# Decay attention by head place: 32-row score blocks, four heads weighed in column groups, a finer stage order

### Which function is being tuned?

```python
x_n = _ln(x, ln1_w, ln1_b)
q = split(x_n @ q_w + q_b); k = split(x_n @ k_w + k_b); v = split(x_n @ v_w + v_b)   # (b, H, t, K)
phi_q = jax.nn.elu(q) + 1.0
phi_k = jax.nn.elu(k) + 1.0
lam = jnp.maximum(jax.nn.sigmoid(x_n @ dec_w + dec_b), LAM_MIN)     # one decay per head and token
v_ext = jnp.concatenate([v, ones], axis=-1)
# out_i = sum_j prod_{t in (min(i,j), max(i,j)]} lam_t * (phi_q_i . phi_k_j) v_j
out = _lion(phi_q, phi_k, v_ext, lam)
attn = out[..., :K] / jnp.maximum(out[..., K:], EPS)
x = residual + (attn @ o_w + o_b)
x2 = _ln(x, ln2_w, ln2_b)
x = x + (gelu(x2 @ f1_w + f1_b) @ f2_w + f2_b)
```

### What was edited?

Heads are taken by place: step i handles head 4 x (i mod 4) + i div 4, so that the four heads of a round lie in four different blocks of 32 channels. One mask then serves a round: groupmask keeps the round's head in every 32-row block. Scores are made for two heads at a time, each over its own 32 rows and into its own bank (0 and 1). The product of scores and decay goes into one of eight buffers instead of two (four are in the feed-forward's hidden tile, two in kf and kb). Weighing waits for all four heads of a round and then takes, chunk by chunk, the four heads in four column groups. Every round now uses bank 2. The norms are split into a part before GpSimd's inverse root and one behind it, GpSimd's root steps stand by themselves, and all planned times are new (the plan's length falls from 123.8 to 79.1 us).

```diff
-HEADS_FROM, HEAD_TIME = 33.7, 3.56
+HEADS_FROM, HEAD_TIME = 31.3, 1.7
 DONE = HEADS_FROM + HEAD_TIME * LH
-TIMES = DONE + 33.1
+TIMES = DONE + 20.6
...
-        absd, dec, at = two("absd", [P, 2, T]), two("dec", [P, 2, T]), two("at", [P, 2, T])
+        absd, dec, at_own = two("absd", [P, 2, T]), two("dec", [P, 2, T]), two("at", [P, 2, T])
+        at = [[hidden[p][:, n, :] for n in range(FC)] + [at_own[p][:, 0, :], at_own[p][:, 1, :]]
+              + [t[p][:].rearrange("p c h k -> p (c h k)") for t in (kf, kb)] for p in range(2)]
...
+        def head_of(i):
+
+            return LR * (i % LR) + i // LR
+
+        def head_time(i):
+
+            return HEADS_FROM + HEAD_TIME * i
+
+        def in_time(events):
+
+            return sorted(events, key=lambda event: event[0])
+
+        pe_heads = in_time([(head_time(i) - 2.0, "diff", i) for i in heads] + [(head_time(i) + 0.2, "scores", i) for i in heads[::2]]
+                           + [(head_time(LR * u) + (2.5 if u else 1.0), "inter", u) for u in rounds]
+                           + [(head_time(LR * u + LR) - 0.7, "intra", u) for u in rounds]
+                           + [(head_time(LR * u + LR) + 0.7, "turn", u) for u in rounds])
+        act_heads = in_time([(head_time(i) - 1.5, "decay", i) for i in heads] + [(head_time(LR * u + LR) - 0.1, "un", u) for u in rounds])
+        dve_heads = in_time([(head_time(LR * u) - 1.0, "mask", u) for u in rounds]
+                            + [(head_time(i) + (0.0 if i % 2 else 0.9), "at", i) for i in heads]
+                            + [(head_time(LR * u + LR) + 1.2, "attn", u) for u in rounds])
...
+            def s_rstd2(it, p):
+                inverse_root(it, p, "ln2")
+
             def s_hob(it, p):
-                inverse_root(it, p, "ln2")
                 gp.tensor_tensor(hob[p][:], h[p][:], rows[:, 1:2, :].broadcast_to([P, CH, D]), ALU.add).then_inc(G.sig(p, "hob"), 1)
...
+            def normed(it, p, tag, src, dst):
                 ve.wait_ge(G.sem[p], G.at(tag + "rstd", it))
...
-            def s_mask(i):
+            def mask(it, p, u):
+                if u == 0:
+                    ve.wait_ge(G.sem[p], G.at("phiq", it))
+                if u >= 2:
+                    ve.wait_ge(M.sem[p], M.at(f"scores{LR * (u - 1) - 2}", it))
+                ve.tensor_scalar(qm[p][:, u % 2, :], phiq[p][:], groupmask[:, u:u + 1], None, ALU.mult).then_inc(V.sig(p, f"mask{u}"), 1)
+
+            def weigh(it, p, i):
+                ve.wait_ge(M.sem[p], M.at(f"scores{i - i % 2}", it))
+                ve.wait_ge(S.sem[p], S.at(f"dec{i}", it))
+                if i >= 2 * LR:
+                    ve.wait_ge(M.sem[p], M.at(f"intra{i // LR - 2}", it))
+                ve.tensor_tensor(at[p][i % (2 * LR)], bank(p, i % 2), dec[p][:, i % 2, :], ALU.mult).then_inc(V.sig(p, f"at{i}"), 1)
+
+            def divide(it, p, u):
+
+                ve.wait_ge(M.sem[p], M.at(f"turn{u}", it))
+                turned = bank(p, 2).rearrange("p (c r w) -> p c r w", c=CH, r=LR)
+                ve.tensor_scalar(rden[p][:], turned[:, :, :, LK:LK + 1], LION_EPS, None, ALU.max).then_inc(V.sig(p, f"floor{u}"), 1)
+                ve.wait_ge(V.sem[p], V.at(f"floor{u}", it))
+                ve.reciprocal(rden[p][:], rden[p][:]).then_inc(V.sig(p, f"inv{u}"), 1)
+                ve.wait_ge(V.sem[p], V.at(f"inv{u}", it))
+                ve.tensor_tensor(attn[p][:, :, :, u], turned[:, :, :, 0:LK], rden[p][:].broadcast_to([P, CH, LR, LK]), ALU.mult).then_inc(V.sig(p, f"attn{u}"), 1)
+
+            def at_step(step, n):
                 def go(it, p):
-                    if i == 0:
-                        ve.wait_ge(G.sem[p], G.at("phiq", it))
-                    if i >= 2:
-                        ve.wait_ge(M.sem[p], M.at(f"scores{i - 2}", it))
-                    ve.tensor_scalar(qm[p][:, i % 2, :], phiq[p][:], headmask[:, i:i + 1], None, ALU.mult).then_inc(V.sig(p, f"mask{i}"), 1)
-                return go
-
-            def s_at(i):
-                def go(it, p):
-                    ve.wait_ge(M.sem[p], M.at(f"scores{i}", it))
-                    ve.wait_ge(S.sem[p], S.at(f"dec{i}", it))
-                    if i >= 2:
-                        ve.wait_ge(M.sem[p], M.at(f"intra{i - 2}", it))
-                    ve.tensor_tensor(at[p][:, i % 2, :], bank(p, 0), dec[p][:, i % 2, :], ALU.mult).then_inc(V.sig(p, f"at{i}"), 1)
-                return go
-
-            def s_attn(r):
-                def go(it, p):
-
-                    ve.wait_ge(M.sem[p], M.at(f"turn{r}", it))
-                    turned = bank(p, 1 + r % 2).rearrange("p (c g w) -> p c g w", c=CH, g=4)
-                    ve.tensor_scalar(rden[p][:], turned[:, :, :, LK:LK + 1], LION_EPS, None, ALU.max).then_inc(V.sig(p, f"floor{r}"), 1)
-                    ve.wait_ge(V.sem[p], V.at(f"floor{r}", it))
-                    ve.reciprocal(rden[p][:], rden[p][:]).then_inc(V.sig(p, f"inv{r}"), 1)
-                    ve.wait_ge(V.sem[p], V.at(f"inv{r}", it))
-                    ve.tensor_tensor(attn[p][:, :, r], turned[:, :, :, 0:LK], rden[p][:].broadcast_to([P, CH, 4, LK]), ALU.mult).then_inc(V.sig(p, f"attn{r}"), 1)
+                    step(it, p, n)
                 return go
...
+            ve.tensor_reduce(groupmask[:], headmask[:].rearrange("p (r u) -> p u r", r=LR), AX.X, ALU.add).then_inc(picks_ready, 1)
...
+            run(ve, [(3.8, s_ln1), (6.4, s_ln1out), (10.0, s_ln2), (12.7, s_ln2out), (15.8, s_tq), (16.6, s_tk), (17.4, s_zb), (17.7, s_vaug), (21.0, s_ll),
+                     (22.5, s_cum), (26.3, s_ktok), (28.4, s_states)]
+                + [(t, at_step(kinds[kind], i)) for t, kind, i in dve_heads]
+                + [(DONE + 4.1, s_x1), (DONE + 7.5, s_ln3out), (DONE + 16.5, s_y)])
 
...
+            def unturned(it, p, u):
+                ac.wait_ge(M.sem[p], M.at(f"intra{u}", it))
+                if u:
+                    ac.wait_ge(M.sem[p], M.at(f"turn{u - 1}", it))
+                ac.activation(un[p][:], bank(p, 2), ACT.Copy).then_inc(S.sig(p, f"un{u}"), 1)
...
             def diff(it, p, i):
 
+                h = head_of(i)
                 pe.wait_ge(S.sem[p], S.at(f"abs{i - 1}" if i else "etok", it))
                 for c in range(CH):
                     cs = slice(c * P, (c + 1) * P)
-                    pe.matmul(bank(p, 3)[:, cs], pick[:, i, :], cum3[p][:, cs], start=True, stop=False, skip_group_check=True)
-                    ins = pe.matmul(bank(p, 3)[:, cs], cum3[p][:, cs], unpick[:, i, :], start=False, stop=True, skip_group_check=True)
+                    pe.matmul(bank(p, 3)[:, cs], pick[:, h, :], cum3[p][:, cs], start=True, stop=False, skip_group_check=True)
+                    ins = pe.matmul(bank(p, 3)[:, cs], cum3[p][:, cs], unpick[:, h, :], start=False, stop=True, skip_group_check=True)
                 ins.then_inc(M.sig(p, f"diff{i}"), 1)
 
             def scores(it, p, i):
 
+                u = i // LR
                 pe.wait_ge(V.sem[p], V.at(f"at{i - 1}" if i else "r0", it))
-                pe.wait_ge(V.sem[p], V.at(f"mask{i}", it))
+                pe.wait_ge(V.sem[p], V.at(f"mask{u}", it))
                 for c in range(CH):
                     cs = slice(c * P, (c + 1) * P)
-                    ins = pe.matmul(bank(p, 0)[:, cs], phik[p][:, cs], qm[p][:, i % 2, cs], start=True, stop=True)
+                    for n in (i, i + 1):
+                        rs = slice(32 * (n % LR), 32 * (n % LR) + 32)
+                        ins = pe.matmul(bank(p, n % 2)[:, cs], phik[p][rs, cs], qm[p][rs, u % 2, cs], start=True, stop=True)
                 ins.then_inc(M.sig(p, f"scores{i}"), 1)
 
-            def inter(it, p, r):
+            def inter(it, p, u):
 
                 pe.wait_ge(G.sem[p], G.at("sp5", it))
 
-                pe.wait_ge(V.sem[p], V.at(f"attn{r - 2}" if r >= 2 else "r0", it))
+                pe.wait_ge(V.sem[p], V.at(f"attn{u - 1}" if u else "r0", it))
                 first = True
                 for c in range(CH):
                     cs = slice(c * P, (c + 1) * P)
                     for n, q in ([(c - 1, qf[p])] if c else []) + ([(3 + c, qb[p])] if c < CH - 1 else []):
-                        ins = pe.matmul(bank(p, 1 + r % 2)[:, cs], stp[p][:, n, r].rearrange("p g w -> p (g w)"), q[:, cs],
+                        ins = pe.matmul(bank(p, 2)[:, cs], stp[p][:, n, u].rearrange("p r w -> p (r w)"), q[:, cs],
                                         start=first, stop=False, skip_group_check=True)
                         first = False
-                ins.then_inc(M.sig(p, f"inter{r}"), 1)
-
-            def intra(it, p, i):
-                g = i % 4
-                pe.wait_ge(V.sem[p], V.at(f"at{i}", it))
+                ins.then_inc(M.sig(p, f"inter{u}"), 1)
+
+            def intra(it, p, u):
+
+                pe.wait_ge(V.sem[p], V.at(f"at{LR * u + LR - 1}", it))
                 for c in range(CH):
                     cs = slice(c * P, (c + 1) * P)
```

(84 more changed lines are left out.)

25 lines of the change are left out of this document (17 added, 8 removed).

### What did one profiled run look like?

How to read it: one execution, slowest core, us unless ns; L and a number is a source line. 1 busy time by engine, 2 the same in 40 slices (tenths; PEclk the granted TensorE clock), 3 DMA queues, 4 the chain that set the end, 5 groups by cost and what they waited for, 6 DMA issues and landing times.

```text
span 4280.1 us, 77772 instructions
## 1 busy us (share of the span) xinstructions
PE 3928.8 (92%) x25100; PEld 2041.2 (48%) x25100; DVE 3062.4 (72%) x6175; ACT 2673.2 (62%) x3330; POOL 1426.0 (33%) x1236
## 2 busy tenths in 40 slices
PE   5998989998983999999999999989999998999997
PEld 4777777777772333333333333333333333333332
DVE  4655555555542688888878888877888887888885
ACT  2444444444440477777667777766777766777775
POOL 2322222222213333333443333434333444333332
PEclk9999999999995699999989999989999998999998
DMA  1000000000003343344333443433334333334341
GB/s 26 8 15 8 8 15 8 15 8 8 15 4 68 46 61 61 55 61 69 60 61 55 62 61 58 68 62 57 56 60 61 61 67 62 59 56 61 56 60 31
DMA packets 159241, 191.58 MB, mean 45 GB/s; under 512 B 28384, under 2 KB 83296, under 8 KB 158832
## 3 DMA queue, kind: packets, MB, share of 16 engines
q1 hardware_dynamic: 158832, 186.32, 27.0%
HBM read 23.66 MB, written 8.44 MB: 7 GB/s over the span
## 4 chain that ended last, share of the span: by engine, by line
PE 49%; DVE 9%; issue 7%; POOL 2%; ACT 1%; DMA 0%; SPq 0%; DVEq 0%; POOLq 0%; ACTq 0%
PE b_ps L1335 21%; PE b_ps L1366 14%; DVE b_mx L1150 5%; PE b_ps L1317 3%; PE b_ps L1410 2%; PE b_ps L1404 2%; PE b_ps L1390 2%; PE b_ps L1418 2%; DVE b_nm L1158 1%; ACT b_nrows L1260 1%; PE b_ps L1374 1%; DVE b_hx L1133 0%; PE b_ps L1349 0%; DVE b_stats L1120 0%; DVE b_xi L1133 0%
## 5 line engine op out<-in xcount | busy, mean ns | idle before, releaser
L1150 DVE TENSOR_REDUCE b_mx<-b_ps 128x1 f32<-128x512 f32 x3072 | 1974.8, 685 | 488.6 <-PE b_ps L1335 461.0
L1228 ACT ACTIVATE b_prob<-b_ps 128x1024 f32<-128x1024 f32 x1536 | 1572.8, 1024 | 657.3 <-PE b_ps L1349 604.3
L1335 PE MATMUL b_ps<-b_kst,b_qst 48*128 48x512 f32 x3072 | 1293.7, 479 | 94.8 <-DVE b_mx L1150 61.6
L1349 PE MATMUL b_ps<-b_qst,b_kst 50*128 50x512 f32 x3072 | 1277.1, 474 | 0.0
L1335 PEld LDWEIGHTS b_ps<-b_kst,b_qst 48*128 48x128 f32 x3072 | 534.7, 190 | 1145.3 <-DVE b_mx L1150 1016.6
L1366 PE MATMUL b_ps<-b_prob,b_vaug 128*32 128x512 f32 x6144 | 848.1, 625 | 0.6 <-ACT b_prob L1228 0.6
L1349 PEld LDWEIGHTS b_ps<-b_qst,b_kst 50*128 50x128 f32 x3072 | 528.7, 189 | 11.2 <-issue 8.1
L1067 POOL TENSOR_TENSOR b_qp<-b_qf,b_splitter 128x512 f32<-128x512 f32 x96 | 99.9, 1041 | 1261.4 <-ACT b_qf L1244 1261.4
L475 DVE TENSOR_TENSOR a_at<-a_ps,a_dec 128x512 f32<-128x512 f32 x256 | 176.2, 688 | 336.2 <-ACT a_dec L549 238.4
L545 ACT ACTIVATE a_absd<-a_ps 128x512 f32<-128x512 f32 x256 | 152.9, 597 | 405.2 <-PE a_ps L645 405.2
L654 PE MATMUL a_ps<-a_qm,a_phik 128*128 128x128 f32 x2048 | 290.0, 285 | 49.2 <-DVE a_at L475 33.7
(11 more groups left out here) (211 smaller groups left out, 5239.3 us busy)
## 6 DMA issues: line engine op xcount, KB each, us to landing
b_kst<-b_kp SPq DMA_DIRECT2D x576, 128.0 KB, 4.5
b_qst<-b_qp SPq DMA_DIRECT2D x576, 128.0 KB, 4.7
a_x<-in_x SPq DMA_DIRECT2D x16, 256.0 KB, 2.9
x_mid<-a_xn SPq DMA_DIRECT2D x16, 256.0 KB, 2.4
b_xi<-x_mid SPq DMA_DIRECT2D x16, 256.0 KB, 2.8
b_xo<-x_mid SPq DMA_DIRECT2D x16, 256.0 KB, 2.8
out<-b_hx SPq DMA_DIRECT2D x16, 256.0 KB, 2.6
a_modb<-mod_rows SPq DMA_DIRECT2D x16, 192.0 KB, 3.6
```

Of the source, the lines that this page charges most:

```text
L1150: ve.tensor_reduce(mx[s % 2][:, k // CH, k % CH:k % CH + 1], s1_bank[k % 2], AX.X, ALU.max).then_inc(max_done.sem, 1)
L1228: ac.activation(prob[n % PRING][:, 2 * (hs % 2):2 * (hs % 2) + 2, :], s2_bank[hs % 2], ACT.Exp).then_inc(exp_done.sem, 1)
L1335: pe.matmul(s1_bank[k % 2], qst[s % RING][rows, h % 4, c * P:(c + 1) * P].bitcast(FP32R), kst[s % RING][rows, h % 4, :].bitcast(FP32R), st ...
L1349: ins = pe.matmul(s2_bank[hs % 2][:, half, :], kst[s % RING][rows, j, c * P:(c + 1) * P].bitcast(FP32R), qst[s % RING][rows, j, :].bitcast ...
```

### How long did it take before?

| | before |
|---|---|
| median of 3 runs | 4270.59 us (4268.08 to 4275.6) |
| the profiled execution | 4281.99 us, span 4280.1 us |
| TensorE busy in the span | 3928.8 us (92%) |
| VectorE | 3062.4 us (72%) |
| ScalarE | 2673.2 us (62%) |
| GpSimd | 1426.0 us (33%) |

### What happened to the run time?

New time over old: 1.0066, so slower.

The changed kernel took 4298.9 us in the median (4287.3 to 4319.7) against 4273.6 us of the kernel before (4261.7 to 4278.6) in the same comparison: a ratio of 1.0066, 95% interval 1.0047 to 1.0085. It is slower by 0.7%, where 8% less had been forecast.

A forecast was written before the change was run, and what follows sets the result against it. The prediction took TensorE to bound the first stage; scores (145 us) and weighing (195 us) sum to 340 us, taken as 350 us, for a likeliest time of 3920 us, range 3815 to 4040.

The forecast's parts named there:

- Work taken from TensorE shortens the span nearly one for one: First stage: TensorE, busy 667 of 740 us, bounds it until another engine or the waits take over.
- The terms of the sum: First stage, TensorE: scores minus 145 us and weighing minus 195 us, together 340 us.
- Scores in halves: First stage, TensorE: two heads' scores side by side take half of 290.0 us, minus 145 us; called the less certain term.
- Weighing of four heads in column groups: First stage, TensorE: weighing falls from 266.7 us to 71 us at about 35 ns a matmul, minus 195 us.
- the forecast 340: First stage: us saved on TensorE by scores and weighing together, before rounding up to 350.
- Of a sequence's time, TensorE's busy 67 us fall to about 46: First stage, each 74.6 us sequence: TensorE's work comes near VectorE's 42 us at most and ScalarE's 34.
- In-order waits show more: First stage: waits of engines working in fixed order become more visible; no size of its own.
- the norms' split: First stage: splitting the norms fills some waits; no size of its own, 350 us taken after a sum of 340.
- The danger that was named, the single bank: First stage rounds: one bank's chain, some 5 us, keeps the round's length; time near 4290 us; slower was given 0.04.

### Why was the prediction wrong?

**The main cause.** TensorE's work did not set the stage's pace, so the time that the smaller matmuls freed became waiting. In the stage TensorE was busy 955.7 us where it had been 1100.5, 145 us less, and stood idle 293 us where it had been 123, 170 us more; the stage ended 25 us later. From a sequence's first copied round to its fourth the time fell from 52.4 to 39.4 us; from there to the first copied round of the next sequence it grew from 22.9 to 38.7 us, 15.8 us for the 13.0 gained. About 65 of the 575 matmul instructions that go with one sequence moved across with the new order of steps, and TensorE waits longer in both parts: over two sequences its idle time grew from 8.7 to 17.0 us between the first copied round and the fourth, and from 6.7 to 19.9 us between sequences.

**What makes the waits** was shown in part. The new order alone is enough for a long stretch: with the old work, matmuls, masks and banks as before, in the new order, it came to 46.2 us and the kernel to 4451.9 us, 4.1% slower than before (4279.4 us on that chip). Before, the plan put 57.0 of each 61.9 us under heads; after, 27.2 of 39.55. What then lies between the heads is the end of one sequence and the start of the next, step behind step across four engines; between 60 and 1000 us, TensorE's wait for the third norm there is 5.1 us at its longest, where before none for a norm was longer than 1.3 us. But order and work don't price apart: in the new order the smaller work took 3.3% off, and with the old heads' spacing and stage times it added 9.4%, for 4675.6 us.

**"Work taken from TensorE shortens the span nearly one for one" is the step that failed.** It rested on TensorE being busy 667 of 740 us. That share said that TensorE was nearly full, not that it would stay the bound with a third less to do. Afterwards it was busy 570 of the same 740 us and waited for norms, products, absolute differences and divisions. The plainest evidence goes both ways: with 832 matmuls of zero weights added where TensorE waits, 226 us of busy time, the changed kernel became 1.3% faster; with the smaller matmuls in the old spacing of the heads the kernel was 9.4% slower than before.

**The terms of the sum were right in size.** Scores in halves, two heads side by side in 32-row blocks: 1.16 us for a pair where one head had taken 1.06 to 1.11. Weighing of four heads in column groups: 1.08 us where one head had taken 1.06. By these a sequence saves 7.7 to 8.5 and 12.6 us, 325 to 338 us for sixteen, an estimate beside the forecast 340. At the clock that was granted, the scores fell from 290.0 to 170.3 us and the weighing from 266.7 to 91.0, 295 us together. The Trainium skill, page "TensorEngine Tiling (Array Packing)", section "Restrictions and Gotchas", says that different row tiles write to different PSUM banks; the change keeps to that, and the pair's 1.16 us shows the overlap here.

**"Of a sequence's time, TensorE's busy 67 us fall to about 46" failed too, and here the clock shows.** Over the whole stage its busy time fell from 68.8 to 59.7 us a sequence. The granted clock, 60 to 800 us, went from 0.97 to 0.81: freed time became idle time, and where TensorE had idled the clock went to its lower level, 1.2 GHz (busy 2.23 of 5 us, and a granted clock of 0.50 in the 5 us behind). At the lower clock the work that stayed got longer: the same 352 matmuls of a sequence's rounds kept TensorE busy 26.7 us at a clock of 0.98, in rounds of 34.8 us, and 39.1 us at 0.65, in rounds of 48.0 us. The Trainium skill, page "TensorE: Matmul & The Clock Gate", Part 1, states that the throttled clock is the default and activity releases it; by that rule the trace agrees, as the clock rose from 0.81 to 0.94 when TensorE was filled. The clock isn't the whole loss: with it at 0.94 the kernel was still at 4244.2 us, 320 us above the forecast.

**"In-order waits show more" was said and priced at nothing.** These waits, of engines that take their steps in a fixed order, were set against a gain from the norms' split, and the sum of 340 us was rounded up to 350. The new order, with the old work in it, cost 4.1%.

**The danger that was named, the single bank, was real and small.** With the carried-in part moved right ahead of the weighing, so that the scores no longer stand behind the division of the round before, the rounds fell from 39.4 to 35.3 us and the kernel to 4235.8 us, 1.6% less than the changed kernel, with the clock up from 0.81 to 0.86 as well. With this and the filling together it took 4258.5 us at a clock of 0.90, so the two don't add, and the stretch between the rounds stayed at 38.4 us. The prediction's price for this danger, a time near 4290 us, came close to the measured 4298.9 by luck: it would have had a round keep its length, and the rounds got shorter; the time was lost to other waits and to the clock.

**What stays open.** The new work isn't simply good and the new order simply bad: the new work with the old spacing had rounds of 69.5 us at a clock of 0.71, and its order inside a round was neither kernel's, so the old order with the new work was not measured clean. Which order lets the smaller matmuls show was not found, nor which single dependence in the stretch binds. Moving the third norm's end and the feed-forward 4.5 us later took the wait for the norm away, but one of up to 3.3 us for the weighted keys came in its place; the stretch got 1.7 us shorter and the rounds 5.9 longer, for 4363.9 us. No run had the changed kernel's work at the clock of before, so the clock's share isn't measured by itself.

### What carries over to other kernels?

A TensorE that is busy 90% of the time in a kernel of two lanes with a fixed order is not proof that its work sets the pace: before pricing a saving one for one, take the period apart into its parts in the trace, and ask which chain of waits is left in each part once the work has shrunk. When work and order change together, measure each alone and both together: here the new order with the old work cost 4.1%, the new work with the old spacing 9.4%, and the two together 0.7%, so a price taken from one of them says little of the other. And count the clock: time freed on TensorE that turns into waits can lower the granted clock, so that the work that stays gets longer.

### What did the runs show of the hardware?

f32 matmuls over two different blocks of 32 rows, into two banks, ran side by side: 16 instructions in 1.16 us, where 8 over 128 rows had taken 1.06 to 1.11. Four column groups of 32 took 32 instructions in 1.08 us, where 8 in one group had taken 1.06. With matmuls of zero weights added where TensorE waits, the granted clock was 0.94 against 0.81. The mean granted clock could alternate from one sequence to the next, 0.98 in one sequence's rounds and 0.65 in the next one's, with the same 352 matmuls in both.
